# A conditioned low-rank layer on one core: group 3's loads ahead of the bias wait, the first groups reordered, and one copy moved from ScalarE to GpSimd

## The chip, the cores and the metric

The kernel runs on one core of a Trainium2 chip. The metric is the device time of one execution in microseconds (us), taken as the median of several runs. A profile is one further execution, recorded instruction by instruction; its span runs from the first to the last recorded event, and its own device time is a little more than the span.

Five engines work side by side and meet only through semaphores: PE (TensorE, the matrix unit), DVE (VectorE), ACT (ScalarE), POOL (GpSimd) and SP (SyncE, which here only issues transfers). Each takes its instructions strictly in order, so an instruction that waits holds up all that stand behind it on its engine.

## The reference

With 128 batches, 64 rows of x per batch, 256 features and rank 16:

```python
z1 = jnp.einsum('bfi,bir->bfr', x, v[:, 0]) / inch     # inch = 256
z  = jnp.einsum('bfr,bor->bfo', z1, u[:, 0]) / r        # r = 16
y  = jnp.einsum('bfi,oi->bfo', x, W) + fc_bias + z + b
x  = x + gelu(y)                                        # exact gelu
```

Here u and v are both the batch's own side input, and b is its conditioning row. All is float32.

## The kernel before

The batches are worked in 16 groups (g = 0 to 15) of 8. A group's input (x, v and u, 896 KB) arrives as one transfer, `load(g)`, or, for the groups 0 to 3, in four pieces (`x0`, `x1`, `v`, `u`) with `load_piece`. To keep float32's accuracy in a faster number format, each operand is split into a high part (a rounded copy) and a low part (what the rounding left), and products of high and low parts are summed. So for each group:

- ACT rounds x, v and u (`split_x`, `split_v`, `split_u`: `x_hi`, `v_hl`, `u_hi`), rounds the masked z1 (`round_z1`) and computes gelu on y.
- DVE makes `x_lo` (`split_x`, L375, or `split_x_chunk`, L369, for the early chunks), multiplies z1 by a mask that keeps each batch's own block (`mask_z1`, L390), splits z1 into high and rest (`split_z1`, L396 and L399), and adds the residual (`add_residual`, L380).
- POOL makes the low parts of v and u (`split_v`, L233; `split_u`, L238), and for the groups 2 and 3 that of x's second chunk (`split_x_last`, L243).
- PE computes z1 from x and v (`ranks`, L489, into `pz`), the large product x times W (`main`, L498, into `py`), and the low-rank part (`finish`: `low_rank_hi`, L538, from z1's split, then `low_rank_lo`, L543).

The operand of `low_rank_lo` is the selector tile `z1_sel`: its first 64 partitions hold a copy of z1's high half, and 8 further ones constant selector rows that pick the bias out of `u_lo_bias`. (The profile writes `z_hl` and `z_sel` for `z1_hl` and `z1_sel`.) Before the change ACT makes this copy in `round_z1`, right behind the rounding:

```python
nc.scalar.copy(z1_hl[g % ZBUFS][0:QR, :], pz[g % 2][0:QR, :]).then_inc(z1_hi_ready, 1)
act.wait_ge(z1_hi_ready, g + 1)
nc.scalar.copy(z1_sel[g % ZBUFS][0:QR, :], f32(z1_hl[g % ZBUFS][0:QR, :])).then_inc(z1_sel_ready, 1)
```

The order of the work on every engine is written out by hand: for the groups 0 to 3 line by line, from group 4 on as a loop. In DVE's loop an iteration is `split_x(g + 1)`, `mask_z1(g)`, `add_residual(g - 2)`, `split_z1(g)`; in PE's it is `ranks(g)`, `main(g)`, `finish(g - 1)`; in POOL's `split_v(g + 1)`, `split_u(g)`, where `split_v` waits for DVE's `x_lo` of the same group. `x_hi(g + 1)` and `x_lo(g + 1)` may be written only once `ranks(g - 1)` and `main(g - 1)` have read the buffer, of which there are two.

SP issues all transfers, in one order. The bias rows (`load_bias_rows`, two transfers of 8 KB per group) are copied from a tile that DVE fills early on; SP waits for it once (`bias_lo_ready`). `LOOKAHEAD` is 5, so `load(4)` goes out with the first loads and `load(5)` right behind, ahead of a wait for the end of group 0.

Of the kernel before, what the change touches and what calls it, by code (L numbers as in the profile page):

```python
# [19 lines left out]
QR = QB * R  # L20
# [13 lines left out]
def low_rank_layer(nc, packed, wT, cond_fc_bias, out):  # L34
    with ExitStack() as ctx:
# [111 lines left out]
        def _(sp):  # L147
# [5 lines left out]
            def load(g):  # L153
                sp.dma_start(raw[:, g * IN_LEN:(g + 1) * IN_LEN], packed[g]).then_inc(landed[g], 16)

            def load_bias_rows(g):
                for half in range(2):
                    at = QR + half * QB
                    sp.dma_start(f32(flat(u_lo_bias[g % UBUFS][at:at + QB, :, :])),  # L159
                                 f32(bias_hl[QB * g:QB * (g + 1), half, :])).then_inc(bias_rows[g % UBUFS], 16)  # L160
# [12 lines left out]
                    load_piece(g, piece)  # L173
            for g in range(2):
                load_piece(g, "u")
            sp.wait_ge(bias_lo_ready, 1)
            load_bias_rows(0)
            for piece in ("x0", "x1", "v"):
                load_piece(3, piece)
            load_bias_rows(1)  # L180
            for g in (2, 3):
                load_piece(g, "u")
            load_bias_rows(2)
            for g in range(EARLY, LOOKAHEAD):
                load(g)

            for g in range(G - 2):
                if EARLY <= g + LOOKAHEAD < G:
# [18 lines left out]
        def _(pool):  # L207
# [28 lines left out]
            def split_u(g):  # L236
                pool.wait_ge(u_hi_ready, g + 1)
                nc.gpsimd.tensor_tensor(flat(u_lo_bias[g % UBUFS][0:QR, :, :]), u_of(g)[0:QR, :],  # L238
                                        flat(f32(u_hi[g % UBUFS][0:QR, :, :])), ALU.subtract).then_inc(u_lo_ready, 1)

            def split_x_last(g):
                pool.wait_ge(x_hi_ready, x_hi_count(g, 1))
                nc.gpsimd.tensor_tensor(x_lo[g % 2][:, 1, :], x_of(g)[:, N:2 * N],  # L243
                                        f32(x_hi[g % 2][:, 1, :]), ALU.subtract).then_inc(x_lo_last_ready, 1)

            for c in range(C):
                pool.wait_ge(w_hi_ready, c + 1)
                nc.gpsimd.tensor_tensor(w_lo[:, c, :], w_raw[:, c, :], f32(w_hi[:, c, :]),  # L248
                                        ALU.subtract).then_inc(w_lo_ready, 1)
            split_v(0)  # L250
            split_v(1)
            split_x_last(2)
            split_v(2)
            split_u(0)
            split_x_last(3)
            split_v(3)
            split_u(1)
            split_v(4)
            split_u(2)
            split_u(3)  # L260
            for g in range(4, LAST):
                split_v(g + 1)
                split_u(g)
            split_u(LAST)

        @block.scalar
        def _(act):
# [39 lines left out]
            def round_z1(g):  # L307
                act.wait_ge(z1_masked, g + 1)
                if g >= ZBUFS:
                    act.wait_ge(y_done, g - ZBUFS + 1)  # L310
                nc.scalar.copy(z1_hl[g % ZBUFS][0:QR, :], pz[g % 2][0:QR, :]).then_inc(z1_hi_ready, 1)  # L311
                act.wait_ge(z1_hi_ready, g + 1)
                nc.scalar.copy(z1_sel[g % ZBUFS][0:QR, :], f32(z1_hl[g % ZBUFS][0:QR, :])).then_inc(z1_sel_ready, 1)

            def gelu(g):
                act.wait_ge(y_done, g + 1)
# [10 lines left out]
            split_v(2)  # L327
            round_z1(0)
            split_u(0)
            split_x(3)  # L330
            split_v(3)
            round_z1(1)
            split_u(1)
            gelu(0)
            round_z1(2)
            split_x(4)
            split_v(4)
            gelu(1)
            split_u(2)
            round_z1(3)  # L340
            split_u(3)
            for g in range(4, LAST - 1):
                split_x(g + 1)
                split_v(g + 1)
# [18 lines left out]
        def _(dve):  # L363
# [76 lines left out]
            mask_z1(1)  # L440
            split_x_chunk(3, 0)
            split_z1(1)
            add_residual(0)
            mask_z1(2)
            split_x(4)
            split_z1(2)
            add_residual(1)
# [194 lines left out]
```

## Time and profile before

| | before |
|---|---|
| device time, median of 3 runs | 92.83 us (92.76 to 92.91) |
| the profiled execution: its own device time | 92.97 us |
| its span | 91.3 us |
| granted TensorE clock, mean over the span | 0.989 |
| share of the span busy: PE, DVE, ACT, POOL | 88%, 83%, 72%, 44% |
| chain of work that ended last, share by engine: DVE, transfers, SP's queue, ACT | 64%, 10%, 9%, 6% |

The busy shares are means over the whole span. They tell which engine has little room, not which one sets the end in a given stretch; that is read from the idle time ahead of single instructions, which the rows below give in brackets, with what ended it.

### The profile page before, as it was taken

Reading aid. Unit: us, or ns where it says so; the run is one execution under the profiler, and the core shown is the slowest. Engines: PE = TensorE matmul, PEld = TensorE weight load, DVE = VectorE, ACT = ScalarE, POOL = GpSimd, SP = SyncE. Lnnn points to the kernel's source line nnn. Section 1 sums busy time; section 2 is a strip of 40 time slices with the busy share of each in tenths; the row PEclk is TensorE's granted clock in tenths of the full one; section 3 lists DMA queues with packets and bytes.
Section 4 is the critical chain, followed back from the end, with each engine's and each line's share of the span. In section 5 each row is a group of like instructions: output and inputs, shape, how many; then the busy total and the mean of one; then the engine's idle time right before and its main releaser. Section 6 shows DMA issues by size and latency. Waiting matters only on the chain.

```text
span 91.3 us, 1439 instructions
## 1 busy us (share of the span) xinstructions
PE 80.3 (88%) x473; PEld 68.9 (76%) x473; DVE 76.1 (83%) x96; ACT 65.7 (72%) x106; POOL 40.0 (44%) x47
## 2 busy tenths in 40 slices
PE   5869999989479959999999999999999999799810
PEld 3437678978268758989898989898989896799800
DVE  3675999770896699999999999999999999969920
ACT  6144976928809979797979797979797979739410
POOL 5436496940351480808080808080808086650000
PEclk9999999999999999999999999999999999999995
DMA  1799938889989909898999898989898606050594
GB/s 28 257 253 336 376 93 266 251 352 333 337 368 300 351 28 290 341 292 329 296 356 294 343 311 347 292 325 288 323 324 329 265 27 237 0 230 4 198 364 139
DMA packets 7545, 23.89 MB, mean 262 GB/s; under 512 B 945, under 2 KB 2225, under 8 KB 7537
## 3 DMA queue, kind: packets, MB, share of 16 engines
q1 hardware_dynamic: 7536, 23.79, 74.8%
q8 instruction: 4, 0.07, 0.3%
q14 instruction: 5, 0.03, 0.1%
HBM read 15.14 MB, written 8.39 MB: 258 GB/s over the span
## 4 chain that ended last, share of the span: by engine, by line
DVE 64%; DMA 10%; SPq 9%; ACT 6%; issue 4%; PE 2%; ACTq 0%
DVE x_lo L375 16%; DVE raw L380 16%; DVE pz L390 10%; DVE z_rest L396 9%; DVE z_hl L399 9%; DMA cond_fc<-cond_fc_bias 5%; DMA raw<-packed 5%; SPq L159 4%; SPq L150 4%; ACT x_hi L298 2%; PE py L498 2%; ACT z_hl L311 1%; DVE bias L425 1%; ACT py L318 1%; SPq L168 1%
## 5 line engine op out<-in xcount | busy, mean ns | idle before, releaser
L233 POOL TENSOR_TENSOR v_hl<-raw,v_hl 128x256 fp32r<-128x256 f32 x16 | 13.6, 850 | 32.4 <-DVE x_lo L375 29.3
L498 PE MATMUL py<-x_hi,w_hi 128*128 128x512 f32 (+1 forms) x68 | 25.1, 384 | 1.4 <-ACT w_hi L273 1.1
L498 PE MATMUL py<-x_lo,w_hi 128*128 128x512 f32 (+1 forms) x68 | 25.0, 383 | 0.1
L498 PE MATMUL py<-x_hi,w_lo 128*128 128x512 f32 (+1 forms) x68 | 24.7, 378 | 0.0
L238 POOL TENSOR_TENSOR u_lo_bias<-raw,u_hi 64x512 fp32r<-64x512 f32 x16 | 20.6, 1289 | 4.0 <-ACT u_hi L305 4.0
L311 ACT CAST z_hl<-pz 64x512 fp32r<-64x512 f32 x16 | 9.3, 581 | 13.5 <-DVE pz L390 13.5
L489 PE MATMUL pz<-x_hi,v_hl 128*128 128x256 f32 x64 | 16.2, 286 | 1.8 <-POOL v_hl L233 1.8
L380 DVE TENSOR_TENSOR raw<-py,raw 128x1024 f32<-128x1024 f32 x14 | 17.0, 1217 | 0.9 <-ACT py L318 0.7
L375 DVE TENSOR_TENSOR x_lo<-raw,x_hi 128x1024 fp32r<-128x1024 f32 x12 | 14.9, 1246 | 3.3 <-ACT x_hi L298 3.0
L489 PE MATMUL pz<-x_lo,v_hl 128*128 128x256 f32 x64 | 16.0, 283 | 0.0
L498 PEld LDWEIGHTS py<-x_hi,w_hi 128*128 128x128 f32 x68 | 12.6, 189 | 4.1 <-ACT x_hi L287 1.1
L318 ACT ACTIVATE py<-py 128x1024 f32<-128x1024 f32 x15 | 14.9, 999 | 0.0
L498 PEld LDWEIGHTS py<-x_hi,w_lo 128*128 128x128 f32 x68 | 12.7, 188 | 2.6 <-POOL w_lo L248 0.2
L498 PEld LDWEIGHTS py<-x_lo,w_hi 128*128 128x128 f32 x68 | 12.7, 189 | 2.5 <-DVE x_lo L369 0.8
L489 PEld LDWEIGHTS pz<-x_hi,v_hl 128*128 128x128 f32 x64 | 12.2, 191 | 2.8 <-issue 1.7
L396 DVE TENSOR_TENSOR z_rest<-pz,z_hl 64x512 f32<-64x512 f32 x16 | 10.9, 684 | 2.3 <-ACT z_hl L311 1.9
L298 ACT CAST x_hi<-raw 128x1024 fp32r<-128x1024 f32 x12 | 12.5, 1044 | 0.0
L538 PE MATMUL py<-z_hl,u_hi 128*128 128x256 f32 x64 | 10.7, 284 | 1.9 <-DVE z_hl L399 1.9
L489 PEld LDWEIGHTS pz<-x_lo,v_hl 128*128 128x128 f32 x64 | 12.3, 192 | 0.0
L538 PEld LDWEIGHTS py<-z_hl,u_hi 128*128 128x128 f32 x64 | 9.6, 189 | 3.2 <-DVE z_hl L399 2.3
L399 DVE TENSOR_TENSOR z_hl<-z_rest,pz 64x512 fp32r<-64x512 f32 x16 | 11.1, 692 | 0.6
L390 DVE TENSOR_TENSOR pz<-pz,mask 128x512 f32<-128x512 f32 x16 | 11.1, 697 | 0.4
(37 smaller groups left out, 78.0 us busy)
## 6 DMA issues: line engine op xcount, KB each, us to landing
raw<-packed SPq DMA_DIRECT2D x12, 896.0 KB, 7.0
outT<-raw SPq DMA_DIRECT2D x14, 512.0 KB, 3.9
raw<-packed SPq DMA_DIRECT2D x12, 256.0 KB, 4.1
raw<-packed SPq DMA_DIRECT2D x4, 128.0 KB, 4.5
u_lo_bias<-bias_hl SPq DMA_DIRECT2D x32, 8.0 KB
outT<-raw SPq DMA_DIRECT2D x2, 256.0 KB, 3.0
outT<-raw SPq DMA_DIRECT2D x4, 128.0 KB, 2.6
w_raw<-wT SPq DMA_DIRECT2D x2, 128.0 KB, 3.4
```

Source lines behind the costliest of these rows:

```text
L233: nc.gpsimd.tensor_tensor(v_hl[g % 2][:, :, 1, :], v_of(g).rearrange("p (a r) -> p a r", r=QR), f32(v_hl[g % 2][:, :, 0, :]), ALU.subtract ...
L238: nc.gpsimd.tensor_tensor(flat(u_lo_bias[g % UBUFS][0:QR, :, :]), u_of(g)[0:QR, :], flat(f32(u_hi[g % UBUFS][0:QR, :, :])), ALU.subtract). ...
L298: nc.scalar.copy(flat(x_hi[g % 2][:, :, :]), x_of(g)).then_inc(x_hi_ready, C)
L318: nc.scalar.activation(y, y, ACT.Gelu).then_inc(gelu_done, 1)
L375: nc.vector.tensor_tensor(flat(x_lo[g % 2][:, :, :]), x_of(g), flat(f32(x_hi[g % 2][:, :, :])), ALU.subtract).then_inc(x_lo_ready[1], 1)
L380: nc.vector.tensor_tensor(x_of(g), flat(py[g % YBUFS][:, :, :]), x_of(g), ALU.add).then_inc(added, 1)
L390: nc.vector.tensor_tensor(pz[g % 2][:, :], pz[g % 2][:, :], mask[:, :, :, :].rearrange("p q b f -> p (q b f)"), ALU.mult).then_inc(z1_mask ...
L396: nc.vector.tensor_tensor(z1_rest[g % 2][QR:P, :], pz[g % 2][0:QR, :], f32(z1_hl[g % ZBUFS][0:QR, :]), ALU.subtract).then_inc(z1_rest_read ...
L399: nc.vector.tensor_tensor(z1_hl[g % ZBUFS][QR:P, :], z1_rest[g % 2][QR:P, :], pz[g % 2][QR:P, :], ALU.add).then_inc(z1_split, 1)
L489: last = nc.tensor.matmul(pz[s][:, cols], v_hl[s][:, c * NQ + q, :, :].rearrange("p a r -> p (a r)"), x[s][:, c, cols], start=n == 1, stop ...
L498: return nc.tensor.matmul(y, w[:, c, o * P:(o + 1) * P], x[g % 2][:, c, cols], start=(c, n) == (0, 0), stop=False, skip_group_check=True)
L538: return nc.tensor.matmul(y, u_hi[g % UBUFS][:, q, o * P:(o + 1) * P], z1_hl[g % ZBUFS][:, q * QN:(q + 1) * QN], start=False, stop=False, ...
```

## The change

Three things are changed, and nothing else of the computation.

1. SP: the loads of group 3's x and v go out ahead of the wait for the bias, the bias rows of the groups 0 and 1 follow together, and `load(4)` goes ahead of the bias rows of group 2.
2. The copy of z1's high half into `z1_sel` is made by POOL (`copy_z1_hi`), which waits for ACT's rounding. ACT no longer makes it.
3. The order of the first groups is changed on ACT, POOL and DVE: on DVE `mask_z1(2)` goes ahead of `add_residual(0)`; on ACT `split_u` of the groups 1, 2 and 3 come earlier, and `round_z1(2)` comes behind `split_x(4)` and `split_v(4)`; on POOL `split_u(1)` goes ahead of `split_x_last(3)`.

```diff
-            sp.wait_ge(bias_lo_ready, 1)
-            load_bias_rows(0)
             for piece in ("x0", "x1", "v"):
                 load_piece(3, piece)
-            load_bias_rows(1)
+            sp.wait_ge(bias_lo_ready, 1)
+            for g in range(2):
+                load_bias_rows(g)
             for g in (2, 3):
                 load_piece(g, "u")
-            load_bias_rows(2)
             for g in range(EARLY, LOOKAHEAD):
                 load(g)
+            load_bias_rows(2)
...
+            def copy_z1_hi(g):
+                pool.wait_ge(z1_hi_ready, g + 1)
+                nc.gpsimd.tensor_copy(z1_sel[g % ZBUFS][0:QR, :],
+                                      f32(z1_hl[g % ZBUFS][0:QR, :])).then_inc(z1_sel_ready, 1)
...
             split_x_last(2)
             split_v(2)
+            copy_z1_hi(0)
             split_u(0)
+            split_u(1)
             split_x_last(3)
             split_v(3)
-            split_u(1)
+            copy_z1_hi(1)
+            split_u(2)
             split_v(4)
-            split_u(2)
+            copy_z1_hi(2)
             split_u(3)
+            copy_z1_hi(3)
             for g in range(4, LAST):
                 split_v(g + 1)
                 split_u(g)
+                copy_z1_hi(g)
             split_u(LAST)
+            copy_z1_hi(LAST)
...
-                act.wait_ge(z1_hi_ready, g + 1)
-                nc.scalar.copy(z1_sel[g % ZBUFS][0:QR, :], f32(z1_hl[g % ZBUFS][0:QR, :])).then_inc(z1_sel_ready, 1)
...
             split_u(0)
+            split_u(1)
             split_x(3)
             split_v(3)
             round_z1(1)
-            split_u(1)
+            split_u(2)
             gelu(0)
-            round_z1(2)
             split_x(4)
             split_v(4)
+            round_z1(2)
             gelu(1)
-            split_u(2)
+            split_u(3)
             round_z1(3)
-            split_u(3)
...
             split_z1(1)
+            mask_z1(2)
             add_residual(0)
-            mask_z1(2)
             split_x(4)
```

SP's queue from group 2's pieces on (L150 is `load_piece`, L154 `load`, L159 `load_bias_rows`, L164 the store of a finished group); the lines with - are before, those with + are of the change:

```order
 L150 DMA raw<-packed 128x512 x2
 L150 DMA raw<-packed 128x256
+L150 DMA raw<-packed 128x512 x4
+L150 DMA raw<-packed 128x256
+L159 DMA u_lo_bias<-bias_hl 4x512 x4
 L150 DMA raw<-packed 128x512 x2
+L154 DMA raw<-packed 128x1792
 L159 DMA u_lo_bias<-bias_hl 4x512 x2
```

Group 3's x and v now stand directly behind the pieces `u` of the groups 0 and 1, four transfers of bias rows come behind them, and the 128x1792 load of group 4 stands two bias transfers and three loads nearer the wait.

POOL's queue from the low part of v for group 2 on (the first row), before:

```order
L233 TENSOR_TENSOR v_hl<-raw,v_hl 128x4x64
L238 TENSOR_TENSOR u_lo_bias<-raw,u_hi 64x512
L243 TENSOR_TENSOR x_lo<-raw,x_hi 128x512
L233 TENSOR_TENSOR v_hl<-raw,v_hl 128x4x64
L238 TENSOR_TENSOR u_lo_bias<-raw,u_hi 64x512
L233 TENSOR_TENSOR v_hl<-raw,v_hl 128x4x64
```

and the same stretch of the change, down to the low part of v for group 4:

```order
L233 TENSOR_TENSOR v_hl<-raw,v_hl 128x4x64
L248 CAST z_sel<-z_hl 64x512
L238 TENSOR_TENSOR u_lo_bias<-raw,u_hi 64x512 x2
L243 TENSOR_TENSOR x_lo<-raw,x_hi 128x512
L233 TENSOR_TENSOR v_hl<-raw,v_hl 128x4x64
L248 CAST z_sel<-z_hl 64x512
L238 TENSOR_TENSOR u_lo_bias<-raw,u_hi 64x512
L233 TENSOR_TENSOR v_hl<-raw,v_hl 128x4x64
```

The two CASTs are the copies for the groups 0 and 1; the second one now stands behind six instructions that follow v's low part of group 2, and `split_u(2)` stands ahead of v's low part for group 4.

ACT's queue from the rounding of group 3's v (the first row) to that of group 4's v, before:

```order
L282 CAST v_hl<-raw 128x4x64
L311 CAST z_hl<-pz 64x512
L313 CAST z_sel<-z_hl 64x512
L305 CAST u_hi<-raw 128x512
L318 ACTIVATE py<-py 128x1024
L311 CAST z_hl<-pz 64x512
L313 CAST z_sel<-z_hl 64x512
L298 CAST x_hi<-raw 128x1024
L282 CAST v_hl<-raw 128x4x64
```

and of the change (the line numbers are nine to eleven higher there):

```order
L293 CAST v_hl<-raw 128x4x64
L322 CAST z_hl<-pz 64x512
L316 CAST u_hi<-raw 128x512
L327 ACTIVATE py<-py 128x1024
L309 CAST x_hi<-raw 128x1024
L293 CAST v_hl<-raw 128x4x64
```

Between gelu of group 0 (the ACTIVATE) and the rounding of group 4's x stood the rounding and the copy of group 2's z1; now nothing stands there.

## Rows read from the trace of the kernel before

**Rows 1.** Busy time, share of the span and instructions of each engine.

```profile
PE 80.3 (88%) x473; PEld 68.9 (76%) x473; DVE 76.1 (83%) x96; ACT 65.7 (72%) x106; POOL 40.0 (44%) x47
```

**Rows 2.** Timeline, DVE: start, duration, engine, line, operation, [idle before <- releaser].

```profile
35.11 1.23 DVE L375 TENSOR_TENSOR x_lo<-raw,x_hi 128x1024 fp32r<-128x1024 f32 x1
...
76.07 1.22 DVE L375 TENSOR_TENSOR x_lo<-raw,x_hi 128x1024 fp32r<-128x1024 f32 x1
```

**Rows 3.** Timeline, PE: ends of ranks(2) and finish(1), starts of ranks(5), (14), (15).

```profile
18.23 0.28 PE L489 MATMUL pz<-x_lo,v_hl 128*128 128x256 f32 x1
...
19.44 0.71 PE L543 MATMUL py<-z_sel,u_lo_bias 72*128 72x256 f32 x4 [0.39 <-issue]
...
32.91 0.36 PE L489 MATMUL pz<-x_hi,v_hl 128*128 128x256 f32 x1 [1.11 <-POOL v_hl L233]
...
74.91 0.28 PE L489 MATMUL pz<-x_hi,v_hl 128*128 128x256 f32 x1
...
78.13 0.36 PE L489 MATMUL pz<-x_hi,v_hl 128*128 128x256 f32 x1 [0.71 <-POOL v_hl L233]
```

**Rows 4.** Timeline, DVE: add_residual(0), mask_z1(2), split_x(4) and split_x(5).

```profile
18.93 1.23 DVE L380 TENSOR_TENSOR raw<-py,raw 128x1024 f32<-128x1024 f32 x1 [0.67 <-ACT py L318]
20.07 0.69 DVE L390 TENSOR_TENSOR pz<-pz,mask 128x512 f32<-128x512 f32 x1
23.01 1.23 DVE L375 TENSOR_TENSOR x_lo<-raw,x_hi 128x1024 fp32r<-128x1024 f32 x1 [2.25 <-ACT x_hi L298]
...
30.31 1.47 DVE L375 TENSOR_TENSOR x_lo<-raw,x_hi 128x1024 fp32r<-128x1024 f32 x1 [0.72 <-ACT x_hi L298]
```

**Rows 5.** Timeline, ACT: x_hi of group 4, z1's rounding of group 3, x_hi of group 5.

```profile
21.93 1.04 ACT L298 CAST x_hi<-raw 128x1024 fp32r<-128x1024 f32 x1
...
27.57 0.58 ACT L311 CAST z_hl<-pz 64x512 fp32r<-64x512 f32 x1 [2.84 <-DVE pz L390]
...
29.23 1.05 ACT L298 CAST x_hi<-raw 128x1024 fp32r<-128x1024 f32 x1
```

**Rows 6.** Timeline, SP's queue: loads of group 3, bias rows of group 2, first whole loads.

```profile
11.92 1.38 SPq L150 DMA_DIRECT2D raw<-packed  x3
...
15.57 1.23 SPq L159 DMA_DIRECT2D u_lo_bias<-bias_hl  x2
16.84 0.92 SPq L154 DMA_DIRECT2D raw<-packed  x2
```

**Rows 7.** Waits, SP's queue: line, waited for, us in total, times, longest.

```profile
SPq L159 <- DVE bias_hl L433: 2.9, 1, 2.9
```

**Rows 8.** Transfers issued from 16.8 to 17.3 us: size, us from issue to landing.

```profile
raw<-packed SPq DMA_DIRECT2D x1, 896.0 KB, 4.6
```

**Rows 9.** Groups of instructions, POOL: shapes, count, busy us, mean ns, idle before.

```profile
L238 POOL TENSOR_TENSOR u_lo_bias<-raw,u_hi 64x512 fp32r<-64x512 f32 x16 | 20.6, 1289 | 4.0 <-ACT u_hi L305 4.0
...
L222 POOL CAST z_sel<-row 8x512 fp32r<-8x512 f32 x2 | 1.3, 668 | 0.4 <-DVE row L412 0.3
```

**Rows 10.** Timeline, POOL and DVE: one overlap, and one iteration of the loop.

```profile
11.51 1.29 POOL L243 TENSOR_TENSOR x_lo<-raw,x_hi 128x512 fp32r<-128x512 f32 x1 [0.41 <-ACT x_hi L287]
12.77 1.19 POOL L233 TENSOR_TENSOR v_hl<-raw,v_hl 128x256 fp32r<-128x256 f32 x1
...
45.58 0.74 POOL L233 TENSOR_TENSOR v_hl<-raw,v_hl 128x256 fp32r<-128x256 f32 x1 [2.56 <-DVE x_lo L375]
...
12.18 1.17 DVE L369 TENSOR_TENSOR x_lo<-raw,x_hi 128x512 fp32r<-128x512 f32 x1
```

**Rows 11.** Timeline, ACT, DVE and PE: from group 15's z1 to the last block.

```profile
82.49 1.91 ACT L318 ACTIVATE py<-py 128x1024 f32<-128x1024 f32 x2
...
82.68 0.69 DVE L399 TENSOR_TENSOR z_hl<-z_rest,pz 64x512 fp32r<-64x512 f32 x1
83.53 1.23 DVE L380 TENSOR_TENSOR raw<-py,raw 128x1024 f32<-128x1024 f32 x1
...
84.81 0.39 PE L498 MATMUL py<-x_hi,w_hi 128*128 128x256 f32 x1 [0.27 <-DVE raw L380]
```

## The prediction

> **What bounds the kernel now.** I read the busy shares first [rows 1]: PE and DVE have little room, ACT and POOL much. Shares do not say who waits, so next came the timelines of DVE and PE. From 35.11 to 76.07 us DVE runs nine iterations without a gap, 40.96 / 9 = 4.55 us each [rows 2]. PE's ranks(5) starts at 32.91 and ranks(14) at 74.91, nine iterations of 42.00 / 9 = 4.67 us, with no idle time in between [rows 3]. So in the loop both engines are full and neither waits for the other: DVE begins behind its inputs and catches up by 0.12 us an iteration. A shorter instruction on ACT or POOL is worth nothing there. What the loop can gain is only an earlier start, on both engines.
>
> So I looked at what stands ahead of the loop. DVE idles 0.67 us for gelu of group 0, 2.25 us for x_hi(4) and 0.72 us for x_hi(5) [rows 4]. x_hi(4) starts on ACT at 21.93 [rows 5]. Its load was issued at 16.84 [rows 6] and took 4.6 us [rows 8]: it landed at 21.5, and ACT took it up as soon as the copy it was in was over. So the late thing is load(4), and what is late behind it is SP, which waits 2.9 us for the bias [rows 7] with eleven small or partial transfers between that wait and load(4). In the chain of waits it is these steps, then DVE alone, down to the tail.
>
> **The change part by part.** *SP.* The three loads of group 3 take 1.38 us to issue [rows 6]; they now lie within the 2.9 us wait, whose end is set by DVE. Group 2's two bias transfers take 1.23 and go behind load(4). With the short gaps between (11.92 to the next issue 1.43; 15.57 to 16.84 is 1.27), load(4) goes out 1.43 + 1.27 = 2.70 us earlier, at 14.14. At the same 4.6 us it lands at 18.8. The other bound: it only moves as far as the u pieces of the groups 2 and 3 ahead of it, 1.43 us, and lands at 20.1. Behind the moved loads stand the bias rows of the groups 0 and 1; they go out at the same time or 1.4 us earlier. The bias rows of group 2 are needed by finish(2) only, some 9 us later.
>
> *DVE, from ranks(2) to x_lo(4).* ranks(2) ends at 18.23 + 0.28 = 18.51 [rows 3], and nothing ahead of it on PE is moved. mask_z1(2) now comes first, 18.55 to about 19.2, then add_residual(0), until about 20.4 (1.23 us [rows 4], of which the next instruction overlaps a little). Gelu of group 0 ended by 18.9 with two casts ahead of it that now are one, so it is there. x_hi(4), from 18.8 on 1.04 us [rows 5], is there at 19.9; up to a landing at 19.3 it costs DVE nothing. So x_lo(4) can start at 20.40 instead of 23.01: **2.61 us earlier**. The 2.25 us of idle time go, and so does most of the 0.67.
>
> *POOL at that time.* POOL's new row is costed from its own casts of 512 elements, 0.67 us [rows 9]; that is 8 partitions, not 64, but u_lo with 64 and x_lo with 128 partitions both take 1.29 [rows 9, 10], so partitions do not matter. The upper bound is 1.29, the same size with two inputs; the lower is 0.6 (half of the pair's 1.3, rounded down). I take 0.67, the row that is nearest in kind. Replaying POOL from the end of v_lo(2), 12.77 + 1.19 = 13.96 [rows 10]: copy(0) 0.67, u_lo(0) 1.29, u_lo(1) 1.29 with 0.45 for one collision with DVE, x_lo(3) 1.29, v_lo(3) 0.74, copy(1) 0.67 end at 20.36, or 20.2 if starts follow each other as closely as now. Then u_lo(2) begins and lasts until about 21.5. So POOL has no rest from 14 to 21.5 us.
>
> *The collision.* Where DVE's x_lo of 0.69 us began at 12.18 while POOL was in a two-input operation until 12.80, it took 1.17 [rows 10]: an overlap of 0.62 cost 0.48. x_lo(4) at 20.40 meets u_lo(2), which has begun 0.0 to 0.2 earlier, an overlap of about 1.1 to 1.2: **1.0 us lost**. The bounds are 0, if POOL is a little later and DVE goes first, and 1.15. The start of u_lo(2) lies so near to 20.40 that I cannot tell the two apart with certainty; I take the loss since the replay puts POOL first. A late landing of load(4) would hide in the same wait.
>
> The Trainium skill states the rule behind such rows (SBUF — State Buffer, "Who interferes with whom"): a DVE instruction with two inputs in SBUF and a GpSimd instruction that reads SBUF cannot run together, and the later one stands still until the first has ended. By it the whole overlap would be lost, 1.2 us, and the sum below would be 2.4; by the row, which gives back 0.14 of it, 2.6.
>
> *From x_lo(4) to x_lo(5).* Today the order behind z1's rounding of group 3 (27.57 + 0.58 = 28.15 [rows 5]) is copy, u_hi, then x_hi(5) at 29.23. Both go away from there, so x_hi(5) starts 1.1 us earlier relative to the rounding and is ready before DVE has split z1(3). DVE's idle time of **0.72 us** goes [rows 4], and x_lo(5), which took 1.47 beside POOL's u_lo(3), takes 1.23 as in the loop, since u_lo(3) is made earlier: **0.24 us**.
>
> *PE.* low_rank_lo of group 1 now waits for POOL's copy(1), 20.3 instead of 19.44 [rows 3]: PE is 0.9 us later there. Its four matmuls take some 0.55 until the next can start (the row's 0.71 less what the last one overlaps). Then ranks(3), main(3) and finish(2) are one iteration's work, and ranks(4), main(4), finish(3) another: 20.3 + 0.55 + 2 x 4.67 = 30.2 for ranks(5) instead of 32.91, 2.7 us earlier, if nothing on DVE or POOL holds it up; x_lo(4), split z1(2) and their followers are then all earlier than PE needs them. DVE's x_lo(5) is 2.33 earlier and ends 2.57 earlier, so the loop starts as a whole some 2.6 us earlier, and runs as now.
>
> *In the loop* ACT loses a copy off the path. POOL gains one. It rests 2.56 us ahead of v_lo [rows 10], of which 1.22 are DVE's x_lo and 0.14 the signal; so a copy of up to 1.2 us ends before DVE's next x_lo and costs nothing. That cover is the whole reason for the nothing: beyond it each iteration pays.
>
> *Tail.* Gelu of group 13 comes on ACT behind the last copy, at 82.49; without it about 0.6 earlier. DVE's add waits for that until 83.53 and would be free at 82.68 + 0.69 + 0.03 = 83.40 [rows 11]: **0.13 us**. Against it stands v_lo(15), which comes sooner and may catch x_lo(15) at its start: 0.1 us lost at most, and I take it. PE's wait for v_lo(15), 0.71 [rows 3], and its 0.27 [rows 11] give it slack, not a gain.
>
> **Sum.** 2.61 - 1.0 + 0.72 + 0.24 + 0.13 - 0.1 = 2.60 us. The profiled execution took 92.97 us with a span of 91.3, so 1.67 lie around the span and are left alone; it would come to 90.37. It lies 0.14 above the median of the runs, 92.83, from which the forecast is **90.2 us**.
>
> **The rivals.**
>
> *A: no collision.* If x_lo(4) goes ahead of u_lo(2), DVE gains 3.6. PE's own path allows 2.7 + 0.71 + 0.27 = 3.68, so about 89.2. For it: the start of u_lo(2) is known to some 0.2 us only. Against it: POOL has no rest there, so some instruction is met in any case.
>
> *B: POOL holds up PE.* With a copy at its upper bound of 1.29, copy(1) ends 1.24 us later, PE's ranks(5) is 1.5 earlier instead of 2.7, and the tail's 0.98 brings it to 2.4; if collisions also cost POOL twice 0.45 more, 1.5: 90.4 to 91.3, middle 90.9. A landing at 20.1 or later falls in here too. For it: six instructions stand ahead of copy(1). Against it: a one-input cast at 0.67.
>
> *C: slower, since the copy blocks DVE in every iteration.* Above 1.2 us the copy runs into DVE's x_lo, ten times. 0.11 of that is covered by PE's longer iteration. Break-even is at about 1.5 us: then ten times 0.2 and B's late PE use up the gain. At 1.7 us it is ten times 0.4 less the 1.5 left, so 2.5 slower: 95.3. For it: no row has a POOL cast on 64 partitions. Against it: POOL needs 1.29 even with two inputs. [...]
>
> *D: no change.* The start gains nothing if copy(1) ends at 23.0 or later, 2.7 behind the replay, so that ranks(5) stays at 32.91; then 92.8. That needs two copies that are each 1.3 us dearer, which would show in the loop too.
>
> **Chances and range.** Forecast 0.50, A 0.20, B 0.18, C 0.07, D 0.05. A measurement of this kernel tells about 0.2% (0.19 us) from no change. Faster: forecast, A and B, 0.88. Same: D, 0.05. Slower: C, 0.07. The range goes from A's 89.2 less 0.3 for its spread to B's upper end: 88.9 to 91.3; outside lie C, D and little of the others.
>
> **What the next profile would show.** Load(4) issued at about 14.1 and landed near 18.8. DVE's order mask, add, x_lo, with x_lo(4) at 20.4 and lasting over 2 us; if it lasts 1.23, A holds. POOL's cast at 0.6 to 0.7. PE's low_rank_lo of group 1 at about 20.3. ranks(5) near 30.2, and loop iterations still of 4.55 on DVE and 4.67 on PE. x_lo in the loop still at 1.23; more means C. The forecast is wrong if load(4) lands later than 19.3 with no collision to hide it, if copy(1) ends after 21, or if DVE has gaps in the loop.

## The result and the profile after

The changed kernel takes 91.81 us (median of 5 runs, 91.66 to 92.22), the kernel before 92.83 (5 runs beside it, 92.76 to 92.91). The ratio is 0.9883 with an interval of 0.9857 to 0.9909: faster by 1.02 us, in the direction of the forecast, but outside its range of 88.9 to 91.3. The profiled execution took 92.22 us with a span of 90.5; against 92.97 and 91.3 before, it is 0.75 us shorter, and the rows below are read against that 0.75. Ratios, here and below, are of executions in the faster of two states that the kernels show; medians are of all executions.

I looked first at the load that the forecast hangs on. SP's queue after (start, duration, engine, line, operation, tiles, count):

```profile
10.82 2.60 SPq L159 DMA_DIRECT2D u_lo_bias<-bias_hl  x4
13.46 0.92 SPq L150 DMA_DIRECT2D raw<-packed  x2
14.41 0.43 SPq L154 DMA_DIRECT2D raw<-packed  x1
14.89 1.23 SPq L159 DMA_DIRECT2D u_lo_bias<-bias_hl  x2
```

Load(4) is issued at 14.41 instead of 16.84 [rows 6], where I had 14.14. The transfers issued from 14.4 to 14.8 us, with the time to their landing:

```profile
raw<-packed SPq DMA_DIRECT2D x1, 896.0 KB, 7.5
```

It took 7.5 us, not the 4.6 of [rows 8], and landed at 21.9, no earlier than before (21.5). ACT and the chain of waits from 14 to 24 us show what that did (chain: start, us, what held the end up):

```profile
17.60 1.01 ACT L327 ACTIVATE py<-py 128x1024 f32<-128x1024 f32 x1 [0.79 <-PE py L552]
21.97 1.05 ACT L309 CAST x_hi<-raw 128x1024 fp32r<-128x1024 f32 x1 [3.36 <-DMA raw<-packed]
```

```profile
14.41 7.46 DMA raw<-packed
...
21.97 1.06 ACT x_hi L309
23.03 0.02 issue
23.05 1.23 DVE x_lo L384
```

ACT, freed of the copies, stands idle for 3.36 us ahead of x_hi(4). DVE's timeline, to set beside [rows 2, 4] and [rows 11]:

```profile
14.92 0.69 DVE L378 TENSOR_TENSOR x_lo<-raw,x_hi 128x512 fp32r<-128x512 f32 x1
...
18.56 0.70 DVE L399 TENSOR_TENSOR pz<-pz,mask 128x512 f32<-128x512 f32 x1 [0.85 <-PE pz L498]
19.29 1.22 DVE L389 TENSOR_TENSOR raw<-py,raw 128x1024 f32<-128x1024 f32 x1
23.05 1.23 DVE L384 TENSOR_TENSOR x_lo<-raw,x_hi 128x1024 fp32r<-128x1024 f32 x1 [2.53 <-ACT x_hi L309]
...
29.67 1.23 DVE L384 TENSOR_TENSOR x_lo<-raw,x_hi 128x1024 fp32r<-128x1024 f32 x1
...
34.22 1.22 DVE L384 TENSOR_TENSOR x_lo<-raw,x_hi 128x1024 fp32r<-128x1024 f32 x1
...
75.18 1.49 DVE L384 TENSOR_TENSOR x_lo<-raw,x_hi 128x1024 fp32r<-128x1024 f32 x1
...
82.78 1.23 DVE L389 TENSOR_TENSOR raw<-py,raw 128x1024 f32<-128x1024 f32 x1
```

The 0.75 us can be followed row by row. x_lo(4) starts at 23.05, against 23.01 before: nothing gained there. x_lo(5) begins without the idle 0.72 and takes 1.23 instead of 1.47: it ends at 30.90 instead of 31.78, so 0.88 earlier. Nine iterations lie between 34.22 and 75.18, 40.96 / 9 = 4.55 us each, as before: both ends are 0.89 earlier than in [rows 2]. x_lo(15) takes 1.49 instead of 1.22 and gives 0.27 back. The tail, where the add of group 13 no longer waits for ACT, returns 0.13: 82.78 against 83.53 is 0.75, and that stays to the end.

POOL after, to set beside [rows 10], and PE's wait for it:

```profile
14.39 0.61 POOL L248 CAST z_sel<-z_hl 64x512 fp32r<-64x512 f32 x1
14.97 3.04 POOL L238 TENSOR_TENSOR u_lo_bias<-raw,u_hi 64x512 fp32r<-64x512 f32 x2
17.97 1.28 POOL L243 TENSOR_TENSOR x_lo<-raw,x_hi 128x512 fp32r<-128x512 f32 x1
19.21 0.72 POOL L233 TENSOR_TENSOR v_hl<-raw,v_hl 128x256 fp32r<-128x256 f32 x1
19.88 0.60 POOL L248 CAST z_sel<-z_hl 64x512 fp32r<-64x512 f32 x1
20.45 1.28 POOL L238 TENSOR_TENSOR u_lo_bias<-raw,u_hi 64x512 fp32r<-64x512 f32 x1
24.42 0.74 POOL L233 TENSOR_TENSOR v_hl<-raw,v_hl 128x256 fp32r<-128x256 f32 x1 [2.69 <-DVE x_lo L384]
```

```profile
20.54 0.74 PE L552 MATMUL py<-z_sel,u_lo_bias 72*128 72x256 f32 x4 [1.54 <-POOL z_sel L248]
...
32.03 0.36 PE L498 MATMUL pz<-x_hi,v_hl 128*128 128x256 f32 x1 [0.39 <-POOL v_hl L233]
```

The second copy ends at 20.48 and PE goes on at 20.54, 0.2 us later than I had replayed it. u_lo(2) runs from 20.45 to 21.73, where DVE has nothing to do. PE's ranks(5) is 0.88 earlier than in [rows 3], not 2.7. So the steps on POOL, ACT and PE up to 20.5 us came about within 0.2 us; the landing did not move.

### The profile page after: what moved, and what is told of

Same layout as the page of the kernel before. It is cut to its first block, busy times and chain, and to the rows that moved or that the text cites. A ratio compares the mean times of both kernels' runs of the same rounds, so it can differ in the third digit from the quotient of the medians.

```text
span 90.5 us, 1439 instructions
## 1 busy us (share of the span) xinstructions
PE 81.0 (90%) x473; PEld 69.7 (77%) x473; DVE 74.8 (83%) x96; ACT 56.1 (62%) x90; POOL 49.2 (54%) x63
## 4 chain that ended last, share of the span: by engine, by line
DVE 67%; DMA 14%; SPq 6%; ACT 3%; issue 3%; PE 2%; ACTq 0%
DVE x_lo L384 17%; DVE raw L389 16%; DVE z_rest L405 11%; DVE z_hl L408 11%; DVE pz L399 10%; DMA raw<-packed 8%; DMA cond_fc<-cond_fc_bias 6%; SPq L159 3%; SPq L150 2%; PE py L507 2%; ACT z_hl L322 1%; ACT x_hi L309 1%; SPq L168 1%; DVE bias L434 1%; DVE x_lo L378 1%
## 5 line engine op out<-in xcount | busy, mean ns | idle before, releaser
L507 PE MATMUL py<-x_hi,w_hi 128*128 128x512 f32 (+1 forms) x68 | 25.6, 392 | 1.1 <-DVE raw L389 0.5
L233 POOL TENSOR_TENSOR v_hl<-raw,v_hl 128x256 fp32r<-128x256 f32 x16 | 12.6, 786 | 25.6 <-DVE x_lo L384 22.9
L238 POOL TENSOR_TENSOR u_lo_bias<-raw,u_hi 64x512 fp32r<-64x512 f32 x16 | 21.4, 1338 | 0.7 <-ACT u_hi L316 0.7
L552 PE MATMUL py<-z_sel,u_lo_bias 72*128 72x256 f32 x64 | 10.8, 285 | 1.5 <-POOL z_sel L248 1.5
```

Of the source, the lines that this page charges most:

```text
L233: nc.gpsimd.tensor_tensor(v_hl[g % 2][:, :, 1, :], v_of(g).rearrange("p (a r) -> p a r", r=QR), f32(v_hl[g % 2][:, :, 0, :]), ALU.subtract ...
L507: return nc.tensor.matmul(y, w[:, c, o * P:(o + 1) * P], x[g % 2][:, c, cols], start=(c, n) == (0, 0), stop=False, skip_group_check=True)
L552: return nc.tensor.matmul(y, u_lo_bias[g % UBUFS][0:QR + BIAS_ROWS, q, o * P:(o + 1) * P], z1_sel[g % ZBUFS][0:QR + BIAS_ROWS, q * QN:(q + ...
```

## The experiments

Theory **E**: load(4), issued earlier, is served more slowly because it stands behind other loads, so its landing does not move; the gain that is there comes from ACT's and POOL's new orders. Rivals: the one execution was odd (**O**); SP's new order gives the gain (**P**); transfers issued behind load(4) slow it (**Q**); the bias transfers ahead of it do (**W**); the landing stands in a fixed place whatever is done (**F**). The expectations name three more: **S** is E's first form, an early issue that is not served at full rate; **D** says that load(4) is slow because the queue runs dry ahead of the loads; **R** says that long rows make the 16 DMA engines finish unevenly. (F in e9_late's expectation is another one: the landing follows the issue by 7 us.) In each experiment the outputs computed are the whole ones. Each ratio is against the kernel before, run beside it (its medians were 93.01 to 93.44 us).

**e1_again.** The changed kernel as it is, run anew.

> The changed kernel once more. Theory S (the transfer of load(4) does not run at full rate when it is issued earlier): load(4), issued near 14.4 us, lands again at 21 to 22, x_lo(4) starts near 23, the time is 91.6 to 91.9. Rival O (the profiled execution was an odd one): load(4) lands at 18.5 to 19.5 in this profile, x_lo(4) starts before 21.7, and the profiled execution comes to 90.5 or less.

91.85 us, ratio 0.9838 (0.9797 to 0.9878). Load(4), issued at 14.44, took 7.2 us and landed at 21.7. O falls.

**e2_old_sp and e11_only_sp.** The two halves of the change. e2_old_sp is the changed kernel with SP's order of before; e11_only_sp is the kernel before with SP's order of the change:

```diff
-            sp.wait_ge(bias_lo_ready, 1)
-            load_bias_rows(0)
             for piece in ("x0", "x1", "v"):
                 load_piece(3, piece)
-            load_bias_rows(1)
+            sp.wait_ge(bias_lo_ready, 1)
+            for g in range(2):
+                load_bias_rows(g)
             for g in (2, 3):
                 load_piece(g, "u")
-            load_bias_rows(2)
             for g in range(EARLY, LOOKAHEAD):
                 load(g)
+            load_bias_rows(2)
```

> The changed kernel with SP's order of before: the reordering and POOL's copy alone. Theory S: what was gained comes from the copy and the order (0.72 + 0.24 at x_lo(5), 0.13 at the tail), the earlier issue gave nothing, so this stays within 0.3 us of the changed kernel, near 91.8, with load(4) issued at 16.8 and landed at 21.5. Rival P (the earlier issue is worth its 2.7 us in an ordinary execution, and something else takes it back, such as POOL's copy(1) at 20.5): load(4) lands 2 us or more later than in the changed kernel and the time is 92.5 or more.

> The kernel before with SP's new order alone. By theory E load(4), issued near 14.4, lands at 21 to 22, as the kernel before has it; ACT is then still in the rounding and copy of group 2's z1 until 22.0 in any case. So it is within 0.3 us of the kernel before under every theory in which the landing or ACT's old order sets x_hi(4); it would be 1 us or more faster only if the earlier loads helped somewhere that I have not seen.

e2_old_sp: 92.42 us, 0.9884 (0.9834 to 0.9933), beside 0.9838 for e1_again. So the copy and the new orders on ACT, POOL and DVE alone give 1.0 of the 1.6 us by which e1_again's median lies below the kernel before. The intervals overlap, though the median is 0.57 above e1_again's, more than the 0.3 that I had expected. By the six executions of each, SP's move adds an estimated 0.4 us, give or take 0.6; whether it is worth anything beside the other parts, these runs leave open. The load, issued at 16.89 as in the kernel before, took longer than the 4.6 us there and landed at 22.4, not at 21.5:

```profile
raw<-packed SPq DMA_DIRECT2D x1, 896.0 KB, 5.5
```

```profile
22.53 1.05 ACT L309 CAST x_hi<-raw 128x1024 fp32r<-128x1024 f32 x1 [3.23 <-DMA raw<-packed]
```

That is 0.8 us later than in e1_again, and not the 2 or more of P. Its x_lo(4) starts at 23.61 instead of 22.84, 0.77 later, and the two profiled executions differ by 0.75: in these two traces the landing makes the difference.

e11_only_sp: 93.26 us, 0.998 (0.9943 to 1.0017): no gain. The time alone does not decide, because ACT's old order keeps x_hi(4) behind the rounding and the copy of group 2's z1 until 21.8 whatever the load does. The rows do: the load landed at 21.4, where the kernel before has 21.5. Issued at 14.18, from 14.1 to 14.5 us, and ACT's rows:

```profile
raw<-packed SPq DMA_DIRECT2D x1, 896.0 KB, 7.2
```

```profile
21.26 0.62 ACT L313 CAST z_sel<-z_hl 64x512 fp32r<-64x512 f32 x1
21.79 1.04 ACT L298 CAST x_hi<-raw 128x1024 fp32r<-128x1024 f32 x1
```

P falls: by itself, SP's new order gives nothing that could be measured, and without it most of the gain is there.

**e3_alone.** Nothing is issued behind load(4) until group 0 is done.

```diff
             for g in range(EARLY, LOOKAHEAD):
                 load(g)
-            load_bias_rows(2)
...
             for g in range(G - 2):
+                if g == 0:
+                    sp.wait_ge(y_done, 1)
+                    load_bias_rows(2)
```

> The changed kernel with nothing issued behind load(4) until group 0 is finished: the bias rows of group 2 and load(5) go out behind that wait, near 17.5 us. If load(4) is slowed by the transfers that stand behind it (Q), it lands near 18.8 to 19.3, x_lo(4) starts near 20.4 and the time is 90.3 to 91.0, unless load(5) comes late. If it is slow by itself or by what stands ahead of it (S), it lands at 21 or later as before, and the time is 91.7 or more.

91.85 us, 0.9831 (0.9788 to 0.9874). Load(4) issued at 14.31 still took 7.6 us, though the next load went out only at 18.67. Q falls.

**e4_all_ahead and e5_u_ahead.** More is issued ahead of the bias wait: in e4_all_ahead also the pieces `u` and load(4), with all bias rows behind; in e5_u_ahead only the pieces `u`:

```diff
                 load_piece(3, piece)
+            for g in (2, 3):
+                load_piece(g, "u")
             sp.wait_ge(bias_lo_ready, 1)
             for g in range(2):
                 load_bias_rows(g)
-            for g in (2, 3):
-                load_piece(g, "u")
```

> The changed kernel with all first loads up to load(4) ahead of the wait for the bias, and the bias rows of the groups 0 to 2 behind it. Load(4) is issued near 10.4 us and the transfers run without a gap, so by the rate of 380 GB/s in this stretch it lands at 16.5 to 18 under every theory. Then x_lo(4) is set by DVE's order and by POOL: by the prediction's account it meets u_lo(2), starts at 20.4 and lasts over 2 us, and the loop starts 2.3 to 2.6 us earlier than before, 90.1 to 90.6. The price is that the bias rows of group 0 land behind load(4), at 17.5 to 18.5, so that finish(0) ends up to 1.5 us later; if that holds up ranks(2) and mask(2), x_lo(4) starts 21 to 22 and the time is 90.8 to 91.8.

> The changed kernel with the u pieces of the groups 2 and 3 also ahead of the wait for the bias; the four bias transfers stay ahead of load(4), which is issued near 13.4 us, while u(3) is still moving, so that the transfers do not run dry in front of it. Theory D (load(4) is slow since the queue runs dry ahead of it, and its engines then start late and unevenly): it lands at 17 to 18.5. Rival W (the bias transfers ahead of it hold up some of its engines): it lands at 20 or later. If it lands early, x_lo(4) starts near 20.4 and by the prediction's account lasts over 2 us, since it meets u_lo(2); x_lo(5) ends 2.3 to 2.7 us earlier than before; the time is 2.3 to 2.8 us below that of the kernel before. If not, it stays at 1.0 to 1.5 below.

e4_all_ahead: 91.62 us, 0.9805 (0.9759 to 0.9852). Load(4) went out at 10.12, took 8.3 us and landed at 18.4, later than the 16.5 to 18 that I had expected under every theory; and now PE waits for the bias rows behind it:

```profile
18.62 0.71 PE L551 MATMUL py<-z_sel,u_lo_bias 72*128 72x256 f32 x4 [1.41 <-DMA u_lo_bias<-bias_hl]
```

e5_u_ahead: 90.43 us, 0.9706 (0.9668 to 0.9744). Load(4) issued at 12.93 took 6.7 us and landed at 19.65, between D's 17 to 18.5 and W's 20 or later. ACT and DVE there:

```profile
19.75 1.05 ACT L309 CAST x_hi<-raw 128x1024 fp32r<-128x1024 f32 x1 [1.52 <-DMA raw<-packed]
```

```profile
14.68 2.69 DVE L378 TENSOR_TENSOR x_lo<-raw,x_hi 128x512 fp32r<-128x512 f32 x1
...
19.57 1.22 DVE L389 TENSOR_TENSOR raw<-py,raw 128x1024 f32<-128x1024 f32 x1
20.84 1.24 DVE L384 TENSOR_TENSOR x_lo<-raw,x_hi 128x1024 fp32r<-128x1024 f32 x1
```

Here the load is in time, x_lo(4) follows the add without a wait, and the gain is 2.85 us in medians. The rest of the predicted path thus does hand the gain on once the load lands. The bias transfers stand ahead of load(4) here too, which speaks against W, and the landing moves, against F.

**e6_bias_behind.** The bias rows go behind load(4), which is held with the pieces `u` until DVE has made x_lo(2), so that its issue stays near 14.4.

```diff
             sp.wait_ge(bias_lo_ready, 1)
-            for g in range(2):
-                load_bias_rows(g)
+            sp.wait_ge(x_lo_ready[0], 3)
             for g in (2, 3):
                 load_piece(g, "u")
             for g in range(EARLY, LOOKAHEAD):
                 load(g)
-            load_bias_rows(2)
+            for g in range(3):
+                load_bias_rows(g)
```

> The changed kernel with the bias rows of the groups 0 to 2 behind load(4), and the u pieces and load(4) held back until DVE has made x_lo(2), near 12.8 to 13.4 us, so that the transfers run dry for about as long as in the changed kernel but no bias transfer stands ahead. Theory D: load(4), issued at 13.7 to 14.4, lands at 21 or later again. Rival W: it lands at 18.5 to 19.5, all 16 engines within 1 us. The late bias rows hold up finish(0) to 18 or 19 us, so its time is not the point.

One execution, 96.68 us, since finish(0) waits for its bias rows; the landing is the point. Issued at 14.88 with no bias row ahead, load(4) took 7.1 us. W falls; D would have had it so too.

**e7_u_ahead_v4 and e8_guard.** To e5_u_ahead comes POOL's order `split_v(4)` ahead of `split_u(2)`; e8_guard also makes POOL let DVE's x_lo(3) go first:

```diff
             split_u(0)
+            pool.wait_ge(x_lo_ready[0], 4)
             split_u(1)
...
-            split_u(2)
             split_v(4)
+            split_u(2)
```

> As the one with the u pieces ahead, and on POOL v's low part of group 4 ahead of u's of group 2, so that POOL stands still when x_lo(4) is to start. If the collision is what the prediction said, x_lo(4) lasts 1.23 us instead of over 2, and the loop starts up to 1.0 us earlier: 3.2 to 3.7 us below the kernel before. If there is no such collision, or PE is then the limit, it stays within 0.3 us of the one with the u pieces ahead alone. If load(4) lands at 21 or later it shows neither.

> As the last, and POOL waits with u_lo(1) until DVE has made x_lo(3) of the first chunk. In the runs so far that x_lo took 2.07 to 3.94 us where POOL's instructions stood back to back, once 0.69 where DVE was first. With the wait it takes 1.2 at most, and mask(2) is not held up. If that matters, this is 0.3 to 1.0 us faster than the last; if DVE has room there, it is the same, or up to 0.3 slower, since POOL's copy(1) and with it finish(1) come later.

Ratios 0.9661 (0.9609 to 0.9713) and 0.9684 (0.9636 to 0.9732): neither can be told from e5_u_ahead. In e8_guard, x_lo(3) took 0.76 us instead of 2.69, but x_lo(4) started at 20.75, 0.09 earlier, and now waits 0.26 for x_hi(4), whose load landed at 19.57. What DVE saves early it waits out at the load.

**e9_late.** Load(4) is held back until ACT has made u_hi(2), so that the pieces `u` of group 2 and most else have landed.

```diff
+            load_bias_rows(2)
+            sp.wait_ge(u_hi_ready, 3)
             for g in range(EARLY, LOOKAHEAD):
                 load(g)
-            load_bias_rows(2)
```

> The changed kernel with load(4) held back until ACT has rounded u of group 2, near 16.8 us, when the loads ahead of it have landed. Theory E (issued behind other loads, a whole-group load takes about 7 us from issue to landing, since some of the 16 engines serve it late; issued into an empty queue it takes the 4.6 us of the kernel before): it lands at 21.4 to 21.9, no later than in the changed kernel although it goes out 2.4 us later, and the time stays within 0.4 us of the changed kernel, 0.9 to 1.6 below the kernel before. Rival F (the landing simply follows the issue by about 7 us in this stretch): it lands near 24 and the time is 0.5 to 1.5 above the kernel before.

91.90 us, 0.9848 (0.977 to 0.9925). SP, the transfer issued from 16.7 to 17.1 us, and ACT:

```profile
16.75 0.81 SPq L154 DMA_DIRECT2D raw<-packed  x2
```

```profile
raw<-packed SPq DMA_DIRECT2D x1, 896.0 KB, 4.6
```

```profile
21.42 1.05 ACT L310 CAST x_hi<-raw 128x1024 fp32r<-128x1024 f32 x1 [2.80 <-DMA raw<-packed]
```

Issued 2.3 us later than in the changed kernel, the same load takes 4.6 us and is there no later. Both forms of F are gone, the fixed place with e5_u_ahead. D falls too: here the queue had run dry directly ahead of load(4). E holds so far. The stretches around the load's first rows show the difference (columns: stretch, us, busy time of PE, PEld, DVE, ACT, POOL with counts, granted clock, DMA share, GB/s), in e9_late:

```profile
16.50:17.50 1.00, 1.00 (x10) 1.00 (x9) 1.00 (x1) 0.23 (x1) 1.00 (x2) 1.00 0.01 2
...
19.00:21.00 2.00, 1.65 (x11) 1.45 (x12) 1.94 (x3) 0.00 (x0) 2.00 (x3) 1.00 1.03 419
```

in the kernel before:

```profile
17.50:18.00 0.50, 0.50 (x7) 0.50 (x6) 0.47 (x2) 0.50 (x2) 0.50 (x1) 1.00 0.77 152
...
19.00:21.00 2.00, 1.61 (x14) 1.59 (x14) 1.76 (x2) 0.21 (x1) 0.34 (x1) 1.00 0.99 412
```

and in the changed kernel:

```profile
16.00:16.50 0.50, 0.50 (x5) 0.42 (x4) 0.20 (x1) 0.50 (x2) 0.50 (x1) 1.00 1.01 348
16.50:17.50 1.00, 1.00 (x10) 0.95 (x9) 0.96 (x2) 0.32 (x1) 1.00 (x2) 1.00 0.67 201
17.50:19.00 1.50, 1.50 (x13) 1.30 (x11) 0.65 (x2) 1.01 (x1) 1.50 (x2) 1.00 0.84 218
```

Where there is a lull between the pieces `u` and load(4) (2 and 152 GB/s), the load has a slow start too (229 and 181 GB/s from 18 to 19 us), but from 19 us on it moves at 419 and 412. In the changed kernel the lull is shallower and shorter (172 GB/s from 16.5 to 17.0 us, 229 in the next half), and some 170 to 270 GB/s last from 16.5 until 20 us. A lull goes along with the shorter times in these runs: 4.6 us twice, and 5.5 in e2_old_sp (107 GB/s from 17.5 to 18.0 us), against 6.4 to 8.3 elsewhere. That it is their cause is not shown, and e2_old_sp says that it does not fix the time. In e9_late DVE and POOL were at least as busy as in the changed kernel, so these two are not what slows it.

**e10_pieces, e13_quarters, e14_two.** The same bytes at the same place in the queue, cut differently. In `raw` a partition's row of a group is 7 KB. e10_pieces issues x0, x1, v and u apart (rows of 2 and 1 KB), e14_two x apart from v and u (4 and 3 KB), e13_quarters four times 32 partitions (7 KB still). The wait on `landed[4]` is raised to match.

```diff
-            for g in range(EARLY, LOOKAHEAD):
-                load(g)
+            for at, n in PIECES.values():
+                sp.dma_start(raw[:, 4 * IN_LEN + at:4 * IN_LEN + at + n],
+                             packed[4, :, at:at + n]).then_inc(landed[4], 16)
```

> The changed kernel with load(4) issued at the same place as four transfers in pieces (x0, x1, v, u), rows of 1 and 2 KB instead of 7 KB. If the long rows make the engines uneven (R), the last piece lands at 18.5 to 19.8, though it goes out 1.4 us later, and x_lo(4) starts before 21.5, 2 us or more below the kernel before. If the unevenness comes from the place in the queue whatever the rows (E), the pieces land at 21 or later and the time stays 0.6 to 1.4 below the kernel before.

> The changed kernel with load(4) as four transfers of 32 partitions each, rows of 7 KB as in the one transfer. If the long rows make the engines uneven (R), it lands at 21 or later and the time is 0.8 to 1.6 us below the kernel before. If it is the one large transfer as such, the four land by 19.8 and the time is 2.5 us or more below.

> The changed kernel with load(4) as two transfers of all partitions, x with rows of 4 KB and v with u with rows of 3 KB. If the row length matters by degrees (R), the last lands between the four pieces (19.6) and the whole (21.7 to 21.9), near 20.3 to 21, and the time is 1.5 to 2.5 us below the kernel before. If only the longest rows are bad, it lands by 19.5 and the time is 2.5 us or more below.

e10_pieces: 90.02 us, 0.9645 (0.958 to 0.9709). ACT's row, and the stretch from 16.5 to 20.5 us:

```profile
19.61 1.05 ACT L310 CAST x_hi<-raw 128x1024 fp32r<-128x1024 f32 x1 [1.34 <-DMA raw<-packed]
```

```profile
16.50:20.50 4.00, 2.69 (x21) 2.29 (x20) 3.87 (x5) 1.96 (x3) 4.00 (x5) 1.00 0.94 307
```

The same stretch of the changed kernel:

```profile
16.50:20.50 4.00, 2.50 (x21) 2.25 (x19) 3.08 (x4) 1.32 (x2) 4.00 (x6) 1.00 0.78 234
```

e13_quarters: 91.75 us, 0.9863 (0.9799 to 0.9927), ACT and the stretch:

```profile
21.59 1.05 ACT L310 CAST x_hi<-raw 128x1024 fp32r<-128x1024 f32 x1 [3.78 <-PE pz L499]
```

```profile
16.50:20.50 4.00, 2.66 (x21) 2.26 (x20) 3.87 (x5) 1.01 (x1) 4.00 (x5) 1.00 1.01 226
```

(The row names PE as the releaser, which had long been done; it is the load.) e14_two: 91.32 us, 0.9825 (0.9762 to 0.9889); x_hi(4) starts at 21.08.

With four transfers of short rows the load lands at 19.5; with four transfers of 7 KB rows it lands at 21.5, about as late as the single one, at 226 GB/s although the DMA engines are busy throughout; with two transfers of 4 and 3 KB rows it lands at 21.0. So E needs a second condition: the four pieces stand at the same place in the queue and are not late. The number of transfers is not what matters; how the load is cut does, as R had it. By the intervals e10_pieces is faster than both others, which cannot be told apart. That the length of the rows alone does it is not shown, since each transfer of e13_quarters also covers 32 partitions instead of 128. Nor do the GB/s of the stretch tell when the load lands, as load(5) moves in it too: they are 304 in e14_two and 300 in e11_only_sp, with one load of 7 KB rows. On DVE the three runs are alike (x_lo(3) took 3.01, 2.76 and 2.86 us).

The Trainium skill (Perfetto Trace Analysis, "DMA Optimizations") advises to batch small transfers, from 2 KB to 4 or 8 KB, for throughput; its next point allows that smaller pieces may end sooner where the DMA engines are idle. If the sizes are read as those of the rows, this load behind others goes against the first point: it landed at 19.5 us in rows of 2 and 1 KB and at 21.4 to 21.9 in rows of 7 KB, and the measurement decides.

**e12_both.** The version that the runs point to: e8_guard with load(4) in the four pieces of e10_pieces.

> The kernel with the u pieces ahead of the bias wait, v's low part of group 4 ahead of u's of group 2 on POOL, POOL's wait for DVE's x_lo(3), and load(4) in four pieces. Load(4) is all there by 18.5; x_lo(3) is not held up; x_lo(4) starts when add_residual(0) is done, near 20.4, and lasts 1.23. If DVE's start sets the time, the loop starts 3.3 to 3.7 us earlier than before and the time is 3.3 to 4.0 us below the kernel before, 0 to 0.6 less than with the pieces alone. If PE sets it (POOL's copy(1) comes near 20.2, so ranks(5) not before 30.1), it is the same as the pieces alone, 2.8 to 3.4 below.

89.31 us, 0.9563 (0.9522 to 0.9605): 4.05 us below the kernel before, a little past the 3.3 to 4.0 that I had expected, and the fastest of all.

## Why the prediction missed

**The failed step** is the first term of the sum, 2.61 us for x_lo(4): "At the same 4.6 us it lands at 18.8", with its outer bound of 20.1. The issue moved as I had worked out, 14.41 for 14.14. The landing did not: 21.9, past the 19.3 that the prediction itself names as the sign of being wrong. I took one transfer's time as a property of its size, although it holds for the queue that the transfer meets. The last piece `u` ahead of load(4) landed 1.25 us earlier than before (16.82 against 18.07), close to the 1.43 of my outer bound, but load(4) landed 5.05 us behind that piece instead of 3.42. So of the 2.8 us by which 7.46 is above 4.64, some 1.2 are a longer wait for the pieces ahead and 1.6 a slower transfer behind them. The page of the kernel before had the warning in its table of DMA issues (count, KB each, median us to landing):

```profile
raw<-packed SPq DMA_DIRECT2D x12, 896.0 KB, 7.0
```

The twelve whole-group loads have a median of 7.0 us; mine was the lowest. With 7.0 from 14.14 the load lands at 21.1, past the 19.3 up to which I had called it free. Both my bounds came from that same 4.6; I bounded the issue, not the duration. e9_late shows 4.6 again, there with nothing left to wait for ahead of it, and e2_old_sp 5.5 at the old place; e1_again, e3_alone and e11_only_sp, at the new one, show 7.2 to 7.6.

**The collision**, -1.0, did not come, because x_lo(4) no longer fell at 20.4. That is not rival A's way: A had the load in time. In e5_u_ahead, where x_lo(4) starts at 20.84, it took 1.24, and 1.37 at 21.15 in e10_pieces, so that the meeting cost 0.14 at most there. POOL's u_lo(2), from 20.14 to 21.44 in e10_pieces, had been started first and cost DVE 0.14 for an overlap of 0.29. In both of these runs the meeting had come one step earlier, at x_lo(3), which took 2.69 and 3.01 us instead of 0.69, and put DVE off until u_lo(2) was nearly done. The term had the right kind of price at the wrong instruction. Which of the two goes first at x_lo(3) is not fixed: the changed kernel's own trace has DVE ahead by 0.05 us, and in e1_again, the same kernel, POOL was ahead, x_lo(3) took 2.07 and add_residual(0) ended at 21.36 instead of 20.51. There x_lo(4) could not have begun at 20.4 with any load. That the replay came so close up to 20.5 us in the first trace is in part luck.

**The small terms** hold, but for x_lo(15). x_lo(5): predicted 0.72 + 0.24, measured 0.64 + 0.24, as x_lo(4) began 0.04 later and 0.04 went into short gaps between them. Tail: predicted 0.13, measured 0.13. x_lo(15): predicted -0.1 at most, measured -0.27, as it began 0.41 us before v_lo(15) ended. Without the first two terms the sum is 0.72 + 0.24 + 0.13 - 0.1 = 0.99 us; the medians of the runs differ by 1.02, the profiled executions by 0.75. That 0.99 meets 1.02 is in part luck: beside e1_again the medians of the same two kernels differ by 1.58.

**POOL and PE.** The copy takes 0.60 to 0.62 us (I took 0.67). It costs the loop nothing: the iterations stay at 4.55 us with no gap, and rival C falls. The replay put the end of copy(1) at 20.2 to 20.4 and low_rank_lo(1) at 20.3; it is 20.48 and 20.54. PE's ranks(5) came at 32.03 instead of 30.2, since DVE's x_lo(4) held it, not POOL: rival B's time is near, but not its mechanism, except for its clause on a landing at 20.1 or later, which priced that at 90.4 to 91.3 and stopped short of a landing that does not move at all. D, no change, falls as well.

**What stays open** is why a load in rows of 7 KB that follows other loads is served so slowly. In the changed kernel, 7 of the 16 completion marks of load(4) came by 19.1 us and the other 9 from 19.7 to 21.9; in the kernel before all 16 lay between 20.85 and 21.5. So a part of the transfer was done in 4.7 us here too, and the rest was late; what held it was not tried. Open, too, is what SP's new order adds beside the other parts.

## What to carry to other kernels

A transfer's time from issue to landing holds for the queue that it met; ahead of moving it, read the median and the spread of all transfers of its size, and bound the sum by the slow end. When an earlier issue does not land earlier, see when the transfers ahead of it landed and how long it took behind them, and try it cut into pieces with shorter rows. Split a change that touches several engines: here the part that looked largest gave nothing that could be measured by itself, and the others without it gave 1.0 us.

## What the runs showed of the hardware that I had not expected

**Cutting a load of 896 KB into four with rows of 2 and 1 KB made it land some 2 us sooner** (19.5 against 21.4 to 21.9), for 1.85 instead of 0.43 us of issue time on SP.

**A DVE instruction can wait out more than one POOL instruction.** In e3_alone DVE's x_lo(3), 0.69 us when undisturbed, and POOL beside it:

```profile
15.29 3.94 DVE L380 TENSOR_TENSOR x_lo<-raw,x_hi 128x512 fp32r<-128x512 f32 x1
```

```profile
14.91 2.53 POOL L240 TENSOR_TENSOR u_lo_bias<-raw,u_hi 64x512 fp32r<-64x512 f32 x2
17.41 1.27 POOL L245 TENSOR_TENSOR x_lo<-raw,x_hi 128x512 fp32r<-128x512 f32 x1
18.64 1.17 POOL L235 TENSOR_TENSOR v_hl<-raw,v_hl 128x256 fp32r<-128x256 f32 x1
```

It began at 15.29 in the first of POOL's instructions and ended at 19.23, after three of them; only the fourth, 1.17 us instead of 0.72, lost time to it. In e5_u_ahead it took 2.69 and in e4_all_ahead 3.23. In the changed kernel DVE was there 0.05 us ahead of POOL, took 0.69, and POOL's pair took 3.04 instead of 2.53. The Trainium skill (SBUF — State Buffer, "Who interferes with whom") says that such a pair shares a read port which the one that issues first keeps for its whole instruction, while the other is blocked; the changed kernel's rows agree on who waits, with 0.51 lost on POOL. They do not agree on how much: the overlap there was 0.64 us. Wherever one such instruction met one of the other engine, it lost 0.13 to 0.15 us less than the overlap: 0.48 of 0.62 and 0.24 of 0.38 in the kernel before (x_lo(2) and x_lo(5)), 0.51 of 0.64 and 0.27 of 0.41 in the changed one, 0.14 of 0.29 in e10_pieces. The measurement decides. So DVE and POOL meet in more than their semaphores. In e3_alone POOL, once ahead, kept DVE out through three instructions, which is more than the first alone.
